# Resident down weights, smaller gate/up pieces, bf16 transposes and a bias moved off TensorE in a recurrent layer with gated MLP

## The chip, the cores and the metric

One Trainium2 chip, all 8 of its cores, one program. The metric is device time in microseconds (us), that of the slowest core; lower is better. Each core computes 4096 of the 32768 rows, alone: nothing is exchanged between cores.

## The reference

```python
xn = _layernorm(x, axis=-1)            # x: [2, 16384, 1024] f32
# recurrent branch
u  = einsum('bld,ed->ble', xn, W_in) + b_in
h_t = exp(lambda_log) * h_(t-1) + gamma * u_t        # scan over the sequence
s  = einsum('bld,ed->ble', h, W_out) + b_out + xn
# gated MLP, integer weights of scale 1/127, hidden 3072
hid = silu(xn @ wg.T) * (xn @ wu.T)
g  = silu(hid @ wd.T)
out = x + s * g
```

## The kernel before

Each core owns 4096 rows and computes 256 rows before them again (a warm-up for the scan). The rows go in tiles: tile 0 is the warm-up (only transposes, the W_in product and the scan), tiles 1 to 8 have 512 rows each. `D` is 1024 (8 blocks of 128: `NK`), the hidden size 3072 (24 blocks of 128: `NHC`).

The order of the work is written out by hand. `walk()` is run twice: the first time to number the semaphore increments that carry a mark, the second time to append operations (`O`), waits (`W`, on a mark) and drains (`DR`) to a list for each engine. Each engine plays its list in order. There is no planner.

TensorE's list for a tile (`tensor_tile`, L233 to L339) is, in this order:

- **T**: 32 transposes of 128x128 blocks of the normalized rows `xnb` (L245), four into each of 8 slabs, in PSUM banks 0 to 3. ScalarE (L364, even slabs) and VectorE (L418, odd slabs) copy the slabs to `xnbT` as bf16. Slab `kc` from 4 on waits for the copy of slab `kc - 4`.
- **U**: 8 groups of 8 matmuls of 512 columns (L264) with `winT`, into banks 0 and 1 in turn. ScalarE evicts each group with gamma and bias (L379), and VectorE scans it later (L425). The first group waits for slab copies 4 and 5 (its bank and the next) and then for each slab.
- **gate/up**: 24 blocks `c`, each of 8 gate matmuls (L287) and 8 up matmuls (L295) of 512 columns; ScalarE takes silu of the gate (L390), VectorE multiplies it with the up product (L458). The weights come in 12 pieces of 1 MB (two blocks each) into two buffers `wgubuf`; SyncE's queue issues a load (L504) when the last matmul on that buffer is done. Every run of a row inside a piece is 1 KB.
- **S**: 8 groups `b`. Each group begins with a matmul of one row, `ones_sb` times `bout_bf`, that puts b_out into the bank (L310), then 8 matmuls of 512 columns with `woutT` (L315), in banks 0 and 1 in turn. VectorE adds `xnb` (L471, mark `sevac`) into `s_sb`; group `b` waits for eviction `b - 2`.
- **down**: four row blocks `m` in the order 1, 0, 2, 3, each 48 matmuls of 512 columns with `wdfull` (L333), in banks 2m and 2m+1. ScalarE takes silu (L348).

VectorE, after the last gate/up product of the tile, copies the scan's carry (L435), waits for the previous tile's `comb`, does the eight evictions L471, and then the statistics of the next tile (`lnchain`, L185 to L197). ScalarE writes the next tile's `xnb` (L226, f32) during down.

GpSimd's list (`gpsimd_tile`): for each half row block `b` a product and a sum into `xbuf` (L527, L531), each followed by a drain; a store of 512 KB after every second one (L542). After row block 0 it waits for the tile's last down matmul and issues the load of the whole `wdfull` for the next tile (L513, four loads of 1.5 MB); after the last store it waits for it and issues the x load of the tile after next (L139, 2 MB).

At the start SyncE's queue issues: the first half of tile 0's x (L145), three small tables (L150), the second half, tile 1's x (2 MB, L139), five small tables with `bout` and `ones` (L156), then the first gate/up pieces. GpSimd's queue issues `winT` (f32 in memory, bf16 on the chip), waits for it, then `woutT`, `wdfull` and tile 2's x. TensorE waits for all tables before its first transpose (L169, L170). VectorE's list is: statistics of tile 0, a product that needs the tables (L406), statistics of tile 1, slab copies of tile 0. ScalarE's list has the root for tile 1 (L210), which needs those statistics, ahead of tile 0's slab copies too.

Of the kernel before, what the change touches and what calls it, by code (L numbers as in the profile page):

```python
# [10 lines left out]
F32 = mybir.dt.float32  # L11
BF16 = mybir.dt.bfloat16
# [9 lines left out]
NGU = H // 256  # L22
WARM = 256
QINV = 1.0 / 127.0
NSETUP_G = 16 * 2
NSETUP_A = 16 * 3
NSETUP_S = 16 * 5
# [36 lines left out]
def build_nc():  # L64
# [11 lines left out]
    bout_h = di("bout", [1, D])  # L76
    mask_h = di("mask", [128, 1])
    ident_h = di("ident", [128, 128])
    ones_h = di("ones1", [1, 128], BF16)
# [7 lines left out]
    wgubuf = [sb(f"wgubuf{i}", [128, NK * 512], BF16) for i in range(2)]  # L87
    wdfull = sb("wdfull", [128, NHC * D], BF16)
    xbuf = [sb(f"xbuf{i}", [128, 4 * D], F32) for i in range(2)]
    xnb = sb("xnb", [128, 4 * D], F32)  # L90
# [32 lines left out]
    for s in ("s_x0", "s_x1", "s_out0", "s_out1", "s_wgu0", "s_wgu1",  # L123
              "s_wdf", "s_setg", "s_sets", "s_t", "s_v", "s_a", "s_g",
              "s_xh0", "s_xh1", "s_xh2", "s_seta"):
        sems[s] = ctx.enter_context(nc.semaphore(s))
# [3 lines left out]
    def walk():  # L130
# [17 lines left out]
        x0_half(0, "s_xh0")  # L148
        for src, dst in ((eps_h, eps_sb), (ll_h, ll_sb), (ident_h, ident_sb)):
            O("sync", lambda eng, s=src, d=dst: eng.dma_start(d[:, :], s[:, :]),  # L150
              inc="s_seta", n=16)
        x0_half(1, "s_xh1")
        x_load(1, engine="sync", sem="s_xh2")
        for src, dst in ((gam_h, gam_sb), (bin_h, bin_sb), (bout_h, bout_sb),
                         (mask_h, mask_sb), (ones_h, ones_sb)):
            O("sync", lambda eng, s=src, d=dst: eng.dma_start(d[:, :], s[:, :]),  # L156
              inc="s_sets", n=16)
        src_w = win_t.rearrange("(kc p) e -> p kc e", p=128)
        dst_w = winT[:, :].rearrange("p (kc e) -> p kc e", e=D)
        O("gpsimd", lambda eng, s=src_w, d=dst_w: eng.dma_start(d, s),  # L160
          inc="s_setg", n=16, mark=("wcast", 0))
        W("gpsimd", mark=("wcast", 0))
# [70 lines left out]
        def tensor_tile(k):  # L233
# [5 lines left out]
            for kc in range(NK):  # L239
                if kc >= 4:  # L240
                    W("tensor", mark=("Tevac", k, kc - 4))
                elif k >= 2:
                    W("tensor", mark=("dsilu", k - 1, kc))
                for j in range(jw):
                    O("tensor", lambda eng, kc=kc, j=j: eng.transpose(  # L245
                        pb[kc % 4][:, j * 128:(j + 1) * 128],
                        xnb[:, j * D + kc * 128: j * D + kc * 128 + 128],
                        ident_sb[:, :]),
                        inc=None if j < jw - 1 else "s_t",
                        mark=None if j < jw - 1 else ("T", k, kc))  # L250
# [22 lines left out]
            for g in range(NGU):  # L273
                G = (k - 1) * NGU + g
                W("tensor", mark=("wgu", G))
                for cc in range(2):
                    c = 2 * g + cc
                    gb = 2 + 2 * (c % 2)
                    ub = 3 + 2 * (c % 2)
                    if c >= 2:  # L280
                        W("tensor", mark=("gsilu", k, c - 2))
                        W("tensor", mark=("gumul", k, c - 2))
                    elif k >= 2:
                        W("tensor", "s_a",
                          mark=("dsilu", k - 1, 3 if c == 0 else 5))
                    for kc in range(NK):
                        O("tensor", lambda eng, g=g, cc=cc, kc=kc, gb=gb: eng.matmul(  # L287
                            pb[gb][:, 0:512],
                            wgubuf[g % 2][:, kc * 512 + cc * 128: kc * 512 + cc * 128 + 128],
                            xnbT[:, kc * T:(kc + 1) * T],  # L290
                            start=(kc == 0), stop=(kc == NK - 1)),
                            inc=None if kc < NK - 1 else "s_t",
                            mark=None if kc < NK - 1 else ("gmm", k, c))
                    for kc in range(NK):
                        O("tensor", lambda eng, g=g, cc=cc, kc=kc, ub=ub: eng.matmul(  # L295
                            pb[ub][:, 0:512],
                            wgubuf[g % 2][:, kc * 512 + 256 + cc * 128: kc * 512 + 256 + cc * 128 + 128],
                            xnbT[:, kc * T:(kc + 1) * T],
                            start=(kc == 0), stop=(kc == NK - 1)),
                            inc=None if kc < NK - 1 else "s_t",  # L300
                            mark=None if kc < NK - 1 else ("umm", k, c))
# [4 lines left out]
            for b in range(8):  # L306
                m, n = b // 2, b % 2
                if b >= 2:
                    W("tensor", mark=("sevac", k, b - 2))
                O("tensor", lambda eng, b=b, n=n: eng.matmul(  # L310
                    pb[b % 2][:, 0:512], ones_sb[0:1, :],
                    bout_bf[0:1, n * 512:(n + 1) * 512],
                    start=True, stop=False))
                for kc in range(NK):
                    O("tensor", lambda eng, b=b, m=m, n=n, kc=kc: eng.matmul(  # L315
                        pb[b % 2][:, 0:512],
                        hTb[:, kc * T + m * 128: kc * T + m * 128 + 128],
                        woutT[:, kc * D + n * 512: kc * D + n * 512 + 512],
                        start=False, stop=(kc == NK - 1)),
                        inc=None if kc < NK - 1 else "s_t",  # L320
                        mark=None if kc < NK - 1 else ("S", k, b))
            W("tensor", mark=("gumul", k, NHC - 1))
            W("tensor", mark=("gsilu", k, NHC - 1))
            W("tensor", mark=("wdload", k))
# [27 lines left out]
        def scalar_tile(k):  # L352
# [9 lines left out]
            for kc in range(0, NK, 2):  # L362
                W("scalar", mark=("T", k, kc))
                O("scalar", lambda eng, kc=kc, tw=tw: eng.copy(  # L364
                    xnbT[:, kc * T: kc * T + tw], pb[kc % 4][:, 0:tw]),
                    inc="s_a", mark=("Tevac", k, kc))
# [34 lines left out]
        def vector_tile(k):  # L401
# [14 lines left out]
            for kc in range(1, NK, 2):  # L416
                W("vector", mark=("T", k, kc))
                O("vector", lambda eng, kc=kc, tw=tw: eng.tensor_copy(  # L418
                    xnbT[:, kc * T: kc * T + tw], pb[kc % 4][:, 0:tw]),
                    inc="s_v", mark=("Tevac", k, kc))  # L420
# [47 lines left out]
            for b in range(8):  # L468
                m, n = b // 2, b % 2
                W("vector", mark=("S", k, b))  # L470
                O("vector", lambda eng, b=b, m=m, n=n: eng.tensor_tensor(  # L471
                    s_sb[:, m * D + n * 512: m * D + n * 512 + 512],
                    pb[b % 2][:, 0:512],
                    xnb[:, m * D + n * 512: m * D + n * 512 + 512], ALU.add),
                    inc="s_v", mark=("sevac", k, b))
# [17 lines left out]
        def sync_tile(k):  # L493
            if k == 0:
                return
            for g in range(NGU):
                G = (k - 1) * NGU + g
                if G >= 2:
                    k2, g2 = (G - 2) // NGU + 1, (G - 2) % NGU
                    W("sync", mark=("umm", k2, 2 * g2 + 1))  # L500
                src = wgu_t[:, g * 512:(g + 1) * 512].rearrange(
                    "(kc p) h -> p kc h", p=128)
                dst = wgubuf[G % 2][:, :].rearrange("p (kc h) -> p kc h", h=512)
                O("sync", lambda eng, s=src, d=dst: eng.dma_start(d, s),  # L504
                  inc=f"s_wgu{G % 2}", n=16, mark=("wgu", G))

# [9 lines left out]
        def gpsimd_tile(k):  # L516
            if k == 0:
                wd_load(1)
# [5 lines left out]
            for b in ((2, 3, 0, 1, 4, 5, 6, 7) if k < NT else (2, 0, 4, 6)):  # L524
# [12 lines left out]
                if b % 2 == 1 or k == NT:  # L537
# [18 lines left out]
        W("scalar", "s_sets", value=NSETUP_S)  # L556
        O("scalar", lambda eng: eng.copy(bout_bf[:, :], bout_sb[:, :]),
          inc="s_a", mark=("setupA",))
        DR("scalar")

        for k in range(NT + 1):
# [4 lines left out]
            gpsimd_tile(k)  # L566
        W("gpsimd", mark=("store", NT))
# [43 lines left out]
def make_in_maps(inputs):  # L611
# [16 lines left out]
            [np.ascontiguousarray(wg.T).reshape(D, NGU, 256),  # L628
             np.ascontiguousarray(wu.T).reshape(D, NGU, 256)],
# [36 lines left out]
```

How the kernel before makes its waits and increments, by code:

```python
    def play(eng, name):  # L575
        for item in sc.ops[name]:
            if item[0] == "op":
                _, make, inc, n = item
                ins = make(eng)
                if inc is not None:
                    ins.then_inc(sems[inc], n)
            else:
                _, sem, v = item
                eng.wait_ge(sems[sem], v)
```

## Time and profile before

| | us |
|---|---|
| median of 3 runs | 1372.25 |
| lowest, highest run | 1368.17, 1405.78 |
| profiled execution, span of the slowest core (core 0) | 1370.4 |
| spans of the 8 cores | 1355.9 to 1370.4 |
| TensorE busy in the span | 1294.2 |

The span runs from the first to the last instruction of a core; no time of its own is listed for the profiled execution, so its span stands for it. PE is TensorE's matmuls, PEld its weight loads, DVE VectorE, ACT ScalarE, POOL GpSimd, SP SyncE; a name with q is that engine's sequencer, which also issues DMAs. L12 is line 12 of the kernel. Releasers of waits are inferred from semaphore events. `<-` reads "written from", and in waits "waited for".

### The profile page before, as it was taken

Reading aid. Unit: us, or ns where it says so; the run is one execution under the profiler, and the core shown is the slowest. Engines: PE = TensorE matmul, PEld = TensorE weight load, DVE = VectorE, ACT = ScalarE, POOL = GpSimd, SP = SyncE. Lnnn points to the kernel's source line nnn. Section 1 sums busy time; section 2 is a strip of 40 time slices with the busy share of each in tenths; the row PEclk is TensorE's granted clock in tenths of the full one; section 3 lists DMA queues with packets and bytes.
Section 4 is the critical chain, followed back from the end, with each engine's and each line's share of the span. In section 5 each row is a group of like instructions: output and inputs, shape, how many; then the busy total and the mean of one; then the engine's idle time right before and its main releaser. Section 6 shows DMA issues by size and latency. Waiting matters only on the chain.

```text
span 1370.4 us, 15875 instructions; the slowest of 8 cores (1355.9 to 1370.4 us)
## 1 busy us (share of the span) xinstructions
PE 1294.2 (94%) x6032; PEld 588.9 (43%) x6032; DVE 347.0 (25%) x566; ACT 289.9 (21%) x437; POOL 198.9 (15%) x197
## 2 busy tenths in 40 slices
PE   0699999999998999989999899999999999999997
PEld 0444445444453445434454344544445444454443
DVE  1423321223112240123301233022320334012322
ACT  2521123110231112311222112221123110231100
POOL 0000021300312003210042001330031300331002
PEclk9999999999999999999999999999999999999999
DMA  9954405753067410865127640366306652065301
GB/s 209 249 159 154 123 16 176 220 173 93 31 215 219 150 62 31 261 200 153 32 62 248 203 150 14 112 229 213 123 19 189 220 160 90 31 220 178 124 1 62
DMA packets 124782, 190.90 MB, mean 139 GB/s; under 512 B 3491, under 2 KB 101923, under 8 KB 124708
## 3 DMA queue, kind: packets, MB, share of 16 engines
q1 hardware_dynamic: 101524, 103.90, 24.5%
q0 software_dynamic: 23184, 85.99, 20.2%
q8 instruction: 50, 0.82, 0.2%
q14 instruction: 24, 0.20, 0.1%
HBM read 177.29 MB, written 16.78 MB: 142 GB/s over the span
## 4 chain that ended last, share of the span: by engine, by line
PE 87%; DMA 10%; issue 1%; DVE 1%; ACT 0%; SPq 0%; ACTq 0%; DVEq 0%; POOL 0%; POOLq 0%
PE pb L333 24%; PE pb L287 21%; PE pb L295 21%; PE pb L315 9%; PE pb L264 9%; DMA wgubuf<-wgu_t 8%; PE pb L245 2%; DMA ones_sb<-ones 2%; PE pb L310 1%; DVE stats L185 0%; ACT xnb L226 0%; SPq L156 0%; ACT guT L379 0%; DVE xbuf L486 0%; ACT L230 0%
## 5 line engine op out<-in xcount | busy, mean ns | idle before, releaser
L287 PE MATMUL pb<-xnbT,wgubuf 128*128 128x512 bf16 x1536 | 367.0, 383 | 24.9 <-DMA wgubuf<-wgu_t 23.1
L295 PE MATMUL pb<-xnbT,wgubuf 128*128 128x512 bf16 x1536 | 363.7, 380 | 0.0
L333 PE MATMUL pb<-wdfull,hbT 128*128 128x512 bf16 x1536 | 332.8, 379 | 0.0
L458 DVE SCALAR_TENSOR_TENSOR hbT<-pb,siluT 128x512 bf16<-128x512 f32 x192 | 132.8, 692 | 597.7 <-PE pb L295 597.7
L287 PEld LDWEIGHTS pb<-xnbT,wgubuf 128*128 128x128 bf16 x1536 | 149.0, 98 | 214.4 <-issue 41.1
L390 ACT ACTIVATE siluT<-pb 128x512 bf16<-128x512 f32 x192 | 114.6, 597 | 567.3 <-PE pb L287 561.1
L295 PEld LDWEIGHTS pb<-xnbT,wgubuf 128*128 128x128 bf16 x1536 | 150.5, 98 | 182.8 <-issue 2.6
L333 PEld LDWEIGHTS pb<-wdfull,hbT 128*128 128x128 bf16 x1536 | 150.1, 98 | 181.4
L527 POOL TENSOR_TENSOR gslab<-gslab,s_sb 128x512 bf16<-128x512 bf16 x60 | 70.9, 1181 | 812.5 <-ACT gslab L348 805.4
L264 PE MATMUL pb<-xnbT,winT 128*128 128x512 bf16 (+1 forms) x576 | 122.1, 374 | 4.0 <-ACT guT L379 4.0
L315 PE MATMUL pb<-woutT,guT 128*128 128x512 bf16 x512 | 121.6, 381 | 0.0
L531 POOL TENSOR_TENSOR xbuf<-xbuf,gslab 128x512 f32<-128x512 f32 x60 | 74.8, 1247 | 180.0 <-issue 176.0
L264 PEld LDWEIGHTS pb<-xnbT,winT 128*128 128x128 bf16 x576 | 57.5, 100 | 65.4 <-issue 4.7
L418 DVE CAST xnbT<-pb 128x512 bf16<-128x512 f32 (+1 forms) x36 | 23.6, 662 | 242.9 <-PE pb L245 242.7
L425 DVE TENSOR_TENSOR_SCAN guT<-lam_sb,carry,guT 128x512 bf16<-128x512 f32 x64 | 82.7, 1292 | 0.0
L245 PE MATMUL pb<-ident_sb,xnb 128*128 128x128 f32 x272 | 33.8, 282 | 39.4 <-DMA ones_sb<-ones 32.5
L315 PEld LDWEIGHTS pb<-woutT,guT 128*128 128x128 bf16 x512 | 44.8, 98 | 59.9 <-issue 14.5
L379 ACT ACTIVATE guT<-pb,bgam_sb,gam_sb 128x512 bf16<-128x512 f32 (+1 forms) x72 | 54.4, 756 | 57.1 <-PE pb L264 57.1
L471 DVE TENSOR_TENSOR s_sb<-pb,xnb 128x512 bf16<-128x512 f32 x64 | 44.3, 692 | 87.5 <-PE pb L315 87.5
L348 ACT ACTIVATE gslab<-pb 128x512 bf16<-128x512 f32 x64 | 33.9, 601 | 91.4 <-PE pb L333 66.3
L210 ACT ACT_TABLE_LOAD x9 | 11.5, 1283 | 194.9 <-DVE mv L190 194.9
L364 ACT CAST xnbT<-pb 128x512 bf16<-128x512 f32 (+1 forms) x36 | 20.1, 561 | 149.9 <-PE pb L245 149.9
(29 smaller groups left out, 242.4 us busy)
## 6 DMA issues: line engine op xcount, KB each, us to landing
wgubuf<-wgu_t SPq DMA_DIRECT2D x96, 1024.0 KB, 5.8
wdfull<-wd_t POOLq DMA_DIRECT2D x32, 1536.0 KB, 18.7
out<-xbuf POOLq DMA_DIRECT2D x32, 512.0 KB, 3.0
xbuf<-xe POOLq DMA_DIRECT2D x7, 2048.0 KB, 13.1
winT<-win_t POOLq DMA_DIRECT2D x1, 2048.0 KB, 30.3
xbuf<-xe SPq DMA_DIRECT2D x1, 2048.0 KB, 26.0
woutT<-wout_t POOLq DMA_DIRECT2D x1, 2048.0 KB, 18.8
xbuf<-xe SPq DMA_DIRECT2D x2, 512.0 KB, 8.6
```

The costliest lines, as they stand in the source:

```text
L245: O("tensor", lambda eng, kc=kc, j=j: eng.transpose(pb[kc % 4][:, j * 128:(j + 1) * 128], xnb[:, j * D + kc * 128: j * D + kc * 128 + 128] ...
L264: O("tensor", lambda eng, ec=ec, kc=kc, tw=tw: eng.matmul(pb[ec % 2][:, 0:tw], winT[:, kc * D + ec * 128: kc * D + ec * 128 + 128], xnbT[: ...
L287: O("tensor", lambda eng, g=g, cc=cc, kc=kc, gb=gb: eng.matmul(pb[gb][:, 0:512], wgubuf[g % 2][:, kc * 512 + cc * 128: kc * 512 + cc * 128 ...
L295: O("tensor", lambda eng, g=g, cc=cc, kc=kc, ub=ub: eng.matmul(pb[ub][:, 0:512], wgubuf[g % 2][:, kc * 512 + 256 + cc * 128: kc * 512 + 25 ...
L315: O("tensor", lambda eng, b=b, m=m, n=n, kc=kc: eng.matmul(pb[b % 2][:, 0:512], hTb[:, kc * T + m * 128: kc * T + m * 128 + 128], woutT[:, ...
L333: O("tensor", lambda eng, c=c, m=m, n=n: eng.matmul(pb[2 * m + n][:, 0:512], hbT[:, c * T + m * 128: c * T + m * 128 + 128], wdfull[:, c * ...
L379: O("scalar", lambda eng, ec=ec, tw=tw: eng.activation(guT[:, ec * T: ec * T + tw], pb[ec % 2][:, 0:tw], AF.Identity, bias=bgam_sb[:, ec:e ...
L390: O("scalar", lambda eng, c=c: eng.activation(siluT[c % 2][:, :], pb[2 + 2 * (c % 2)][:, 0:512], AF.Silu, scale=QINV), inc="s_a", mark=("g ...
L425: eng.tensor_tensor_scan(hTb[:, ec * T: ec * T + tw], lam_sb[:, ec:ec + 1].broadcast_to([128, tw]), guT[:, ec * T: ec * T + tw], init, ALU ...
L458: O("vector", lambda eng, c=c: eng.scalar_tensor_tensor(hbT[:, c * T:(c + 1) * T], pb[3 + 2 * (c % 2)][:, 0:512], QINV, siluT[c % 2][:, :] ...
L527: O("gpsimd", lambda eng, b=b, m=m, n=n: eng.tensor_mul(gslab[b % 4][:, :], gslab[b % 4][:, :], s_sb[:, m * D + n * 512: m * D + n * 512 + ...
L531: O("gpsimd", lambda eng, b=b, m=m, n=n, p=p: eng.tensor_add(xbuf[p][:, m * D + n * 512: m * D + n * 512 + 512], xbuf[p][:, m * D + n * 51 ...
```

## The change

- **Down weights**: `wdfull` is loaded once, ahead of tile 1. The wait for the last down matmul and the four loads go out of GpSimd's list in tiles 1 to 7.
- **Gate/up pieces**: 24 pieces of 512 KB (one block each, gate and up side by side) into four buffers; the weights are laid out anew in memory, and every run of a row inside a piece is 512 B. A load is issued when the up matmuls four pieces earlier are done.
- **Start**: both halves of tile 0's x go first, then all tables, then tile 1's x. `bout` is now a table of 128x1024 f32 (512 KB). The first gate/up pieces wait for tile 1's x; `woutT` waits for it too; `wdfull` waits for `woutT`.
- **Transposes**: `xnb`, the identity and the slabs in PSUM are bf16.
- **Bias and residual**: the bias matmul L310 goes. VectorE computes, once for each row block (four times in a tile), `resid = xbuf * rstd + bout` over 128x1024 f32, drains, and the eviction becomes `s = (psum + negmr) + resid` in place of `psum + xnb`.
- At the end GpSimd also waits for the store of tile 7.

```diff
-    wgubuf = [sb(f"wgubuf{i}", [128, NK * 512], BF16) for i in range(2)]
+    wgubuf = [sb(f"wgubuf{i}", [128, NK * 256], BF16) for i in range(NWB)]
-    xnb = sb("xnb", [128, 4 * D], F32)
+    xnb = sb("xnb", [128, 4 * D], BF16)
+    resid = [sb(f"resid{i}", [128, D], F32) for i in range(2)]
...
         x0_half(0, "s_xh0")
+        x0_half(1, "s_xh1")
         for src, dst in ((eps_h, eps_sb), (ll_h, ll_sb), (ident_h, ident_sb)):
...
-        x0_half(1, "s_xh1")
-        x_load(1, engine="sync", sem="s_xh2")
         for src, dst in ((gam_h, gam_sb), (bin_h, bin_sb), (bout_h, bout_sb),
-                         (mask_h, mask_sb), (ones_h, ones_sb)):
+                         (mask_h, mask_sb)):
...
+        x_load(1, engine="sync", sem="s_xh2")
...
-        W("gpsimd", mark=("wcast", 0))
+        W("sync", mark=("x", 1))
...
+        W("gpsimd", mark=("wcast", 0))
+        W("gpsimd", mark=("x", 1))
...
                     O("tensor", lambda eng, kc=kc, j=j: eng.transpose(
-                        pb[kc % 4][:, j * 128:(j + 1) * 128],
+                        pb[kc % 4][:, :].bitcast(BF16)[:, j * 128:(j + 1) * 128],
...
-                O("tensor", lambda eng, b=b, n=n: eng.matmul(
-                    pb[b % 2][:, 0:512], ones_sb[0:1, :],
-                    bout_bf[0:1, n * 512:(n + 1) * 512],
-                    start=True, stop=False))
...
+                if n == 0:
+                    O("vector", lambda eng, m=m, p=k % 2: eng.scalar_tensor_tensor(
+                        resid[m % 2][:, :], xbuf[p][:, m * D:(m + 1) * D],
+                        rstd4[:, m:m + 1], bout_sb[:, :], ALU.mult, ALU.add))
+                    DR("vector")
                 W("vector", mark=("S", k, b))
-                O("vector", lambda eng, b=b, m=m, n=n: eng.tensor_tensor(
+                O("vector", lambda eng, b=b, m=m, n=n: eng.scalar_tensor_tensor(
                     s_sb[:, m * D + n * 512: m * D + n * 512 + 512],
-                    pb[b % 2][:, 0:512],
-                    xnb[:, m * D + n * 512: m * D + n * 512 + 512], ALU.add),
+                    pb[b % 2][:, 0:512], negmr4[:, m:m + 1],
+                    resid[m % 2][:, n * 512: n * 512 + 512], ALU.add, ALU.add),
...
-            for g in range(NGU):
-                G = (k - 1) * NGU + g
-                if G >= 2:
-                    k2, g2 = (G - 2) // NGU + 1, (G - 2) % NGU
-                    W("sync", mark=("umm", k2, 2 * g2 + 1))
+            for c in range(NHC):
+                G = (k - 1) * NHC + c
+                if G >= NWB:
+                    k2, c2 = (G - NWB) // NHC + 1, (G - NWB) % NHC
+                    W("sync", mark=("umm", k2, c2))
...
             if k == 0:
+                W("gpsimd", mark=("wcast", 1))
                 wd_load(1)
...
-                    if m == 0 and k < NT:
-                        W("gpsimd", mark=("down_m", k, 3))
-                        wd_load(k + 1)
```

## Rows read from the trace of the kernel before

**Rows 1.** The page: head and TensorE's busy time (us, share, instructions).

```profile
span 1370.4 us, 15875 instructions; the slowest of 8 cores (1355.9 to 1370.4 us)
...
PE 1294.2 (94%) x6032; PEld 588.9 (43%) x6032; DVE 347.0 (25%) x566; ACT 289.9 (21%) x437; POOL 198.9 (15%) x197
```

**Rows 2.** The page: the chain that ended last, shares by engine.

```profile
PE 87%; DMA 10%; issue 1%; DVE 1%; ACT 0%; SPq 0%; ACTq 0%; DVEq 0%; POOL 0%; POOLq 0%
```

**Rows 3.** Windows of tile 2: T with U, then S; last: clock, DMA share, GB/s.

```profile
217.78:235.08 17.30, 17.30 (x97) 9.66 (x96) 2.77 (x4) 9.63 (x15) 4.46 (x5) 1.00 0.78 236
...
323.32:340.53 17.21, 17.21 (x74) 6.46 (x74) 6.11 (x16) 0.00 (x0) 0.00 (x0) 1.00 0.20 62
```

**Rows 4.** Windows of the eight gate/up stages: tile 1, tile 4, the sum.

```profile
75.25:159.14 83.89, 83.46 (x386) 37.06 (x383) 25.45 (x31) 15.11 (x25) 0.00 (x0) 1.00 0.46 141
...
562.21:652.67 90.46, 85.37 (x386) 37.50 (x383) 25.44 (x31) 15.11 (x25) 11.92 (x10) 0.98 0.60 187
...
sum 696.81, PE 671.88 PEld 298.54 DVE 204.62 ACT 120.84 POOL 76.92; mean PE 83.99 PEld 37.32 DVE 25.58 ACT 15.11 POOL 9.61
```

**Rows 5.** Waits of the whole span: total us, times, longest us.

```profile
PE pb L287 <- DMA wgubuf<-wgu_t: 23.1, 17, 2.8
```

**Rows 6.** Chain in order of time, TensorE's pieces: start us, us, what.

```profile
75.25 1.73 PE pb L287 x8
...
161.29 0.32 PE pb L310
161.61 1.83 PE pb L315 x8
...
217.78 3.49 PE pb L245 x32
...
280.04 3.04 PE pb L287 x8
```

**Rows 7.** DMA from 290 to 323 us: queue's packets, MB, share of 16 engines.

```profile
q1 hardware_dynamic: 5197, 5.24, 51.6%
```

**Rows 8.** DMA issues of the whole span: KB each, median us to landing.

```profile
wgubuf<-wgu_t SPq DMA_DIRECT2D x96, 1024.0 KB, 5.8
...
xbuf<-xe POOLq DMA_DIRECT2D x7, 2048.0 KB, 13.1
```

**Rows 9.** Timeline of GpSimd in tile 2: start us, us, operation [idle before].

```profile
222.16 1.15 POOL L527 TENSOR_TENSOR gslab<-gslab,s_sb 128x512 bf16<-128x512 bf16 x1 [0.45 <-ACT gslab L348]
243.49 1.51 POOL L531 TENSOR_TENSOR xbuf<-xbuf,gslab 128x512 f32<-128x512 f32 x1 [20.18 <-issue]
...
265.98 0.75 POOL L139 DMA_DIRECT2D xbuf<-xe  x1 [7.93 <-DMA out<-xbuf]
```

**Rows 10.** Groups by form: busy us, mean ns of one, idle before.

```profile
L471 DVE TENSOR_TENSOR s_sb<-pb,xnb 128x512 bf16<-128x512 f32 x64 | 44.3, 692 | 87.5 <-PE pb L315 87.5
...
L418 DVE CAST xnbT<-pb 128x512 bf16<-128x512 f32 x32 | 22.0, 692 | 241.9 <-PE pb L245 241.7 <-issue 0.2
...
L364 ACT CAST xnbT<-pb 128x512 bf16<-128x512 f32 x32 | 18.7, 585 | 148.6 <-PE pb L245 148.6
...
L486 DVE TENSOR_TENSOR xbuf<-xbuf,gslab 128x512 f32<-128x512 f32 x4 | 6.3, 1575 | 0.3
```

**Rows 11.** Timeline of VectorE where S begins in tile 1.

```profile
160.10 0.58 DVE L435 CAST carry<-guT 128x1 f32<-128x1 bf16 x8
...
161.40 0.69 DVE L471 TENSOR_TENSOR s_sb<-pb,xnb 128x512 bf16<-128x512 f32 x1 [0.72 <-PE pb L315]
```

**Rows 12.** Timeline of the start: VectorE, then ScalarE.

```profile
32.36 0.17 DVE L406 TENSOR_TENSOR bgam_sb<-bin_sb,gam_sb 128x8 f32<-128x8 f32 x1 [12.51 <-DMA ones_sb<-ones]
...
39.76 0.62 ACT L364 CAST xnbT<-pb 128x256 bf16<-128x256 f32 x2
```

**Rows 13.** DMA of the first 32 us: both queues, issues to landing.

```profile
q0 software_dynamic: 1040, 2.10, 49.2%
q1 hardware_dynamic: 2753, 4.31, 45.2%
...
xbuf<-xe SPq DMA_DIRECT2D x1, 2048.0 KB, 26.0
```

More of the change, by code:

```diff
@@ L21 @@
 NHC = H // 128
-NGU = H // 256
 WARM = 256
+NWB = 4
 QINV = 1.0 / 127.0
@@ L26 @@
 NSETUP_A = 16 * 3
-NSETUP_S = 16 * 5
+NSETUP_S = 16 * 4
 class Sched:
@@ L75, in build_nc @@
     bin_h = di("bin", [128, NK])
-    bout_h = di("bout", [1, D])
+    bout_h = di("bout", [128, D])
     mask_h = di("mask", [128, 1])
-    ident_h = di("ident", [128, 128])
-    ones_h = di("ones1", [1, 128], BF16)
+    ident_h = di("ident", [128, 128], BF16)
     out_h = nc.dram_tensor("out", [NT * T, D], F32, kind="ExternalOutput").ap()
@@ L108, in build_nc @@
     bgam_sb = sb("bgam_sb", [128, NK], F32)
-    bout_sb = sb("bout_sb", [1, D], F32)
-    bout_bf = sb("bout_bf", [1, D], BF16)
+    bout_sb = sb("bout_sb", [128, D], F32)
     mask_sb = sb("mask_sb", [128, 1], F32)
-    ident_sb = sb("ident_sb", [128, 128], F32)
-    ones_sb = sb("ones_sb", [1, 128], BF16)
+    ident_sb = sb("ident_sb", [128, 128], BF16)
     eps_h = di_eps = nc.dram_tensor("epsv", [128, 1], F32,
@@ L124, in build_nc @@
               "s_wdf", "s_setg", "s_sets", "s_t", "s_v", "s_a", "s_g",
-              "s_xh0", "s_xh1", "s_xh2", "s_seta"):
+              "s_xh0", "s_xh1", "s_xh2", "s_seta", "s_wgu2", "s_wgu3", "s_win"):
         sems[s] = ctx.enter_context(nc.semaphore(s))
@@ L160, in walk @@
         O("gpsimd", lambda eng, s=src_w, d=dst_w: eng.dma_start(d, s),
[L161 to L162 removed]
+          inc="s_win", n=16, mark=("wcast", 0))
+        W("sync", mark=("x", 1))
         src_w2 = wout_t.rearrange("(kc p) e -> p kc e", p=128)
         dst_w2 = woutT[:, :].rearrange("p (kc e) -> p kc e", e=D)
+        W("gpsimd", mark=("wcast", 0))
+        W("gpsimd", mark=("x", 1))
         O("gpsimd", lambda eng, s=src_w2, d=dst_w2: eng.dma_start(d, s),
@@ L272, in tensor_tile @@
                 return
-            for g in range(NGU):
-                G = (k - 1) * NGU + g
+            for c in range(NHC):
+                G = (k - 1) * NHC + c
                 W("tensor", mark=("wgu", G))
[L276 to L301, printed above, removed]
@@ new lines, in tensor_tile @@
+                gb = 2 + 2 * (c % 2)
+                ub = 3 + 2 * (c % 2)
+                if c >= 2:
+                    W("tensor", mark=("gsilu", k, c - 2))
+                    W("tensor", mark=("gumul", k, c - 2))
+                elif k >= 2:
+                    W("tensor", "s_a",
+                      mark=("dsilu", k - 1, 3 if c == 0 else 5))
+                for kc in range(NK):
+                    O("tensor", lambda eng, G=G, kc=kc, gb=gb: eng.matmul(
+                        pb[gb][:, 0:512],
+                        wgubuf[G % NWB][:, kc * 256: kc * 256 + 128],
+                        xnbT[:, kc * T:(kc + 1) * T],
+                        start=(kc == 0), stop=(kc == NK - 1)),
+                        inc=None if kc < NK - 1 else "s_t",
+                        mark=None if kc < NK - 1 else ("gmm", k, c))
@@ L302, in tensor_tile @@
+                for kc in range(NK):
+                    O("tensor", lambda eng, G=G, kc=kc, ub=ub: eng.matmul(
+                        pb[ub][:, 0:512],
+                        wgubuf[G % NWB][:, kc * 256 + 128: kc * 256 + 256],
+                        xnbT[:, kc * T:(kc + 1) * T],
+                        start=(kc == 0), stop=(kc == NK - 1)),
+                        inc=None if kc < NK - 1 else "s_t",
+                        mark=None if kc < NK - 1 else ("umm", k, c))
             if k == 1:
@@ L318, in tensor_tile @@
                         woutT[:, kc * D + n * 512: kc * D + n * 512 + 512],
-                        start=False, stop=(kc == NK - 1)),
+                        start=(kc == 0), stop=(kc == NK - 1)),
                         inc=None if kc < NK - 1 else "s_t",
@@ L323, in tensor_tile @@
             W("tensor", mark=("gsilu", k, NHC - 1))
-            W("tensor", mark=("wdload", k))
+            W("tensor", mark=("wdload", 1))
             for m in (1, 0, 2, 3):
@@ L364, in scalar_tile @@
                 O("scalar", lambda eng, kc=kc, tw=tw: eng.copy(
-                    xnbT[:, kc * T: kc * T + tw], pb[kc % 4][:, 0:tw]),
+                    xnbT[:, kc * T: kc * T + tw],
+                    pb[kc % 4][:, :].bitcast(BF16)[:, 0:tw]),
                     inc="s_a", mark=("Tevac", k, kc))
@@ L418, in vector_tile @@
                 O("vector", lambda eng, kc=kc, tw=tw: eng.tensor_copy(
-                    xnbT[:, kc * T: kc * T + tw], pb[kc % 4][:, 0:tw]),
+                    xnbT[:, kc * T: kc * T + tw],
+                    pb[kc % 4][:, :].bitcast(BF16)[:, 0:tw]),
                     inc="s_v", mark=("Tevac", k, kc))
@@ L495, in sync_tile @@
                 return
-            for g in range(NGU):
-                G = (k - 1) * NGU + g
-                if G >= 2:
-                    k2, g2 = (G - 2) // NGU + 1, (G - 2) % NGU
-                    W("sync", mark=("umm", k2, 2 * g2 + 1))
-                src = wgu_t[:, g * 512:(g + 1) * 512].rearrange(
+            for c in range(NHC):
+                G = (k - 1) * NHC + c
+                if G >= NWB:
+                    k2, c2 = (G - NWB) // NHC + 1, (G - NWB) % NHC
+                    W("sync", mark=("umm", k2, c2))
+                src = wgu_t[:, c * 256:(c + 1) * 256].rearrange(
                     "(kc p) h -> p kc h", p=128)
-                dst = wgubuf[G % 2][:, :].rearrange("p (kc h) -> p kc h", h=512)
+                dst = wgubuf[G % NWB][:, :].rearrange("p (kc h) -> p kc h", h=256)
                 O("sync", lambda eng, s=src, d=dst: eng.dma_start(d, s),
-                  inc=f"s_wgu{G % 2}", n=16, mark=("wgu", G))
+                  inc=f"s_wgu{G % NWB}", n=16, mark=("wgu", G))
         def wd_load(k):
@@ L555, in walk @@
         O("scalar", lambda eng: eng.activation(lam_sb[:, :], ll_sb[:, :], AF.Exp))
-        W("scalar", "s_sets", value=NSETUP_S)
-        O("scalar", lambda eng: eng.copy(bout_bf[:, :], bout_sb[:, :]),
-          inc="s_a", mark=("setupA",))
         DR("scalar")
@@ L566, in walk @@
             gpsimd_tile(k)
+        W("gpsimd", mark=("store", NT - 1))
         W("gpsimd", mark=("store", NT))
@@ L627, in make_in_maps @@
         "wgu_t": np.ascontiguousarray(np.concatenate(
-            [np.ascontiguousarray(wg.T).reshape(D, NGU, 256),
-             np.ascontiguousarray(wu.T).reshape(D, NGU, 256)],
+            [np.ascontiguousarray(wg.T).reshape(D, NHC, 128),
+             np.ascontiguousarray(wu.T).reshape(D, NHC, 128)],
             axis=2).reshape(D, 2 * H)).astype(bf),
@@ L634, in make_in_maps @@
         "bin": np.ascontiguousarray(b_in.reshape(NK, 128).T),
-        "bout": np.ascontiguousarray(b_out.reshape(1, D)),
-        "ident": np.eye(128, dtype=np.float32),
-        "ones1": np.ones((1, 128), dtype=bf),
+        "bout": np.ascontiguousarray(np.broadcast_to(b_out.reshape(1, D), (128, D))),
+        "ident": np.eye(128, dtype=np.float32).astype(bf),
         "epsv": np.full((128, 1), 1e-5, dtype=np.float32),
```

## The prediction

> **What bounds the kernel now.** I read the head of the page and the busy times first: TensorE is busy 1294.2 of 1370.4 us [rows 1]. The chain that ended last says the same with one addition: 87% TensorE, 10% DMA [rows 2]. So time can be won in two ways only: TensorE's work gets shorter, or the DMA in the chain gets out of its way. VectorE's and ScalarE's busy shares buy nothing by themselves.
>
> The windows by stage then show where the stages stand. In tile 2, T with U takes 17.30 us and S 17.21, each with TensorE busy from end to end at a granted clock of 1.00, so these stages shorten only with their instructions [rows 3]. Gate/up differs. It holds 48 groups of 8 matmuls, and a group takes 1.73 us where nothing disturbs it [rows 6], so a clean stage is 48 x 1.73 = 83.0 us. Tile 1 needs 83.89, tile 4 90.46, and the eight together 696.81 [rows 4]. That is 32.4 us over 8 x 83.0 = 664.4. The waits name the cause: the gate matmuls waited 17 times for `wgubuf`, 23.1 us in all [rows 5]. The other 9.3 us are groups that run slowly after a wait (3.04 us at 280.04 in place of 1.73 [rows 6], in a stage whose mean clock is below 1.00) and short gaps.
>
> Why the pieces come late: a piece of 1 MB is asked for when its buffer is free and is needed one piece of work later, 4 x 1.73 = 6.9 us. Landing takes 5.8 us at the median [rows 8]. The slack is 1.1 us, and any other transfer eats it. The x load of tile 2 is issued at 265.98 [rows 9], and the piece behind it is the late one at 280.04.
>
> **Gate/up pieces and down weights.** With four buffers a piece of 512 KB is asked for when the block four back is done, three blocks ahead of its use: 3 x 3.45 = 10.4 us. Even the landing time of a whole present piece, 5.8 us, leaves 4.6 us. GpSimd's down loads go away too. They held more than the DMA: in tile 2 the sum L531 comes 20.18 us after the product before it, behind a drain that follows those loads [rows 9]. So stores and x load will be issued some 20 us earlier, about when gate/up begins.
>
> The x load stays and still meets the gate/up loads. In a stretch with gate/up loads alone, 5197 packets took 51.6% of 16 engines in 33 us: 52.4 ns for a packet of 1 KB [rows 7]. At that price for each KB, an x load (2 MB, packets of 4 KB) is 32 packets of 210 ns on each engine, and if the engines take packets from the two queues in turn, it lasts 32 x (210 + 26) = 7.6 us, in which half a piece of gate/up comes in against the 2.2 pieces that TensorE uses up. The lead of three pieces covers nearly all of that; I leave 0.7 us a tile. Gain: 32.4 - 8 x 0.7 = 26.8 us. Bounds: 32.4 if all waits go, and below nothing if a 512 B packet costs more than I assume (rivals).
>
> That assumption is the step with the least support: no transfer of size in this trace has packets of 512 B. By bytes one costs 26 ns, by count 52.4. I take a value near 26, as the 1 KB packets and the 4 KB ones of the start (below, 215 ns) cost the same for each byte within 3%. The Trainium skill speaks against the change here: "DMA: Bandwidth & Descriptors" (Bandwidth, "Measured (HBM→SBUF ...)") wants DMAs of at least 1 MiB for 75% of peak, and its "Why small descriptors are slow" adds a fixed 3 cycles to each packet's beats. By the second, an estimate is 19/35 of 52.4, 28 ns instead of 26, and my sum stays; no run here shows it yet.
>
> **S without the bias matmul.** A group now is a bias matmul of 0.32 us and 8 matmuls of 1.83 us [rows 6], 2.15 in all, 17.2 a stage [rows 3]. Without it I take 1.73 for the 8, as in gate/up: 13.8 a stage. VectorE must now keep up. Its eviction reads PSUM plus one more operand as before and takes 0.69 [rows 10]. The new `resid` over 1024 columns has no row; bounds are 1.2 us (twice the 512 columns of L471's 0.69, less a fixed part that is paid once) and 3.15 us (twice L486, whose two operands are f32 in SBUF too, at 1.575 [rows 10], but which runs beside GpSimd in the tail). I take 1.2, since GpSimd has nothing to do during S [rows 3].
>
> Then I step through tile 1. S begins at 159.14, the carry ends at 160.68 [rows 11], `resid` 0 at 162.0, evictions 0 and 1 at 162.75 and 163.45. Group 2 waits for the first of these and begins at 162.85 in place of 162.6: 0.25 us lost once. From there a row block gives TensorE 3.46 us and VectorE 1.2 + 0.1 + 2 x 0.69 = 2.7, so the evictions stay ahead. S is 14.1 us, the gain 3.1 a tile, 24.8 in all. Bounds: 3.4 a tile, and with `resid` at 3.15 us the same steps put the end of group 7 at 177.6, S at 18.4: 1.2 us a tile lost. The carried wait on `comb` of the tile before is no new one, and the next tile's statistics only start earlier, with 41 us of down to hide in.
>
> **bf16 transposes.** T is 3.49 us for 32, 109 ns each [rows 6]. How fast bf16 ones are no row shows; faster than 109 by at most all of it, and slower is excluded as the same columns are read in half the bytes. But the copies take over: ScalarE needs 585 ns for a slab [rows 10], U's first group needs its third copy (slab 4), so U can't begin before about 0.45 + 3 x 0.585 = 2.2 us. VectorE's slab 7 ends near 3.4, and U's first group asks for it at 2.4 + 7 x 0.22 = 3.9, in time. I take U's begin at 2.4, and 0.1 lost where group 2 of U waits for its eviction behind four silus: gain 1.0 a tile, 8 us. Bounds 0 and 1.3. The skill's "TensorE: Matmul & The Clock Gate" ("Back-to-back issue gap") gives about 81 ns for a matmul of 128 columns among weight loads; by it 32 take an estimated 2.6 us and the gain would be 0.9.
>
> **Start.** TensorE's first transposes wait for tables that land at 32.3 us, behind tile 1's x in the queue. But tile 0's slab copies come at 39.76, behind tile 1's statistics on VectorE and its root on ScalarE [rows 12], and these need tile 1's x. So what counts is when that x lands: 3.4 + 26.0 = 29.4 before [rows 13], after which the tables cost another 3 us. Now `bout`'s 128 packets of 4 KB come ahead of it, 896 in all, one for one against `winT`'s. A `winT` packet took 0.492 x 16 x 32 / 1040 = 242 ns [rows 13]; for x's I take 215 (what q1's 45.2% leaves for its 768 big packets after some 1000 gate/up packets at 52 and the small ones at 20). 896 x (215 + 242) / 16 = 25.6 us, and with some 4 us before the stream is under way x lands near 30 instead of statistics beginning at 32.7: 2 us gained, bounds -2 and 7. The late `woutT` and `wdfull` are needed 130 us later. The first gate/up pieces have 40 us.
>
> **Sum.** 26.8 + 24.8 + 8 + 2 = 61.6; 1370.4 - 61.6 = 1308.8. The median of the runs lies 1.9 above the profiled span, so I forecast 1310 us. The likeliest case's own range, from the bounds of T, S, start and the leftover waits, is 1294 to 1328.
>
> **Rivals.**
> - *The packet's count is what costs.* At 52.4 ns a piece is 64 packets an engine, 3.35 us of DMA for 3.45 of work. Four pieces are in the buffers when gate/up begins; the other 20 come after the first 3.45 us, beside 3 MB of x and stores (10 us at rows 7's price). The stage is 3.45 + 20 x 3.35 + 10 + 2.4 (landing less transfer) + 3.45 = 86.3 against my 83.7: 1310 + 8 x 2.6 = 1331 us. For it: the equal price for each byte is shown from 1 KB up only. Against it: the DMA share in tile 1 is 0.46 [rows 4], so more than half is free.
> - *Slower: TensorE becomes bound by gate/up transfers.* By the same line the stage is 19.3 + 20p with p us for a piece. The other gains are used up from a stage of 91.5 us, p = 3.61, that is 56 ns for a 512 B packet; at 62 ns the stage is 98.7 and the time 1310 + 8 x 15 = 1430 us. For it: half the run length in memory on all eight cores at once. Against it: a short packet would have to cost more than one twice as long.
> - *VectorE becomes the bound of S* by a `resid` of 3.15 us: S 18.4, 1310 + 8 x 4.3 = 1345 us. For it L486; against it GpSimd's rest in S.
> - *The loads don't come sooner*, because contention and not depth holds them: the 26.8 us stay, 1337 us. Against it: tile 1, without an x load in its later part, is within 0.9 us of clean.
>
> **How the numbers follow.** Forecast 0.60, packet count 0.19, waits that stay 0.07, VectorE 0.08, slower 0.06. From 1292 (a little under the first case's end) to 1346 (which takes in three rivals) leaves out about 0.1. Two per cent of the median is 27 us, what a measurement of this kernel can tell; faster means under 1345. The first three cases and a part of the fourth lie there, 0.84; the rest of the fourth and dearer mixes 0.10; slower 0.06.
>
> **What would show it.** Right: gate/up windows of 83 to 85 us with waits for `wgubuf` near nothing, 8-matmul pieces of L315's successor at 1.73, S windows near 14, the eight T pieces near 2.4, x of tile 1 landing near 30. Wrong: a DMA share above 0.9 through gate/up, a `resid` far over 1.2 us with S groups waiting for VectorE, U waiting for slab copies past 3 us, or a start that ends later than before.

## The result and the profile after

The changed kernel takes 1321.66 us at the median (1320.68 to 1330.01, 4 runs) against 1371.2 for the kernel before (4 runs too). The ratio is 0.9655, with a 95% interval of 0.962 to 0.969: 47 us gained. An execution in which one die shows a lower granted clock than the other is left out of the ratios, and of the median of the run with the early `resid` below. The forecast was 1310, the range 1292 to 1346. The profiled execution, whose slowest core is core 1 now, has a span of 1319.5 us, 50.9 under that of before. The page's head, busy times and chain:

```profile
span 1319.5 us, 16063 instructions; the slowest of 8 cores (1304.5 to 1319.5 us)
...
PE 1251.8 (95%) x5968; PEld 575.2 (44%) x5968; DVE 379.0 (29%) x598; ACT 287.5 (22%) x436; POOL 168.1 (13%) x169
...
PE 89%; DMA 5%; DVE 3%; issue 1%; ACT 1%; SPq 0%; DVEq 0%; ACTq 0%; POOL 0%; POOLq 0%
```

DMA's share of the chain halves [rows 2], and VectorE's goes from 1% to 3%. The windows by stage say where the 50.9 us come from. First T with U and S of tile 2; then gate/up of tiles 1, 6 and 8, and the sum of all eight:

```profile
215.79:232.12 16.33, 15.96 (x97) 8.10 (x95) 1.70 (x4) 9.44 (x15) 9.83 (x9) 1.00 0.09 34
316.38:330.94 14.56, 13.97 (x65) 6.18 (x64) 11.29 (x20) 0.00 (x0) 0.00 (x0) 1.00 0.13 37
...
72.08:159.79 87.71, 84.54 (x386) 37.90 (x384) 25.44 (x31) 15.11 (x25) 0.00 (x0) 0.98 0.63 186
...
857.50:944.39 86.89, 84.89 (x387) 38.01 (x385) 25.43 (x31) 15.11 (x25) 1.35 (x2) 0.98 0.60 170
...
1172.70:1255.59 82.89, 82.89 (x386) 37.59 (x384) 25.44 (x31) 15.11 (x25) 0.60 (x1) 1.00 0.47 134
sum 677.24, PE 667.56 PEld 301.00 DVE 203.51 ACT 120.90 POOL 8.68; mean PE 83.44 PEld 37.62 DVE 25.44 ACT 15.11 POOL 1.09
```

| part | forecast | measured | from |
|---|---|---|---|
| gate/up | 26.8 | 19.6 | 696.81 - 677.24 |
| S | 24.8 | 21.2 | 8 x (17.21 - 14.56) |
| T with U | 8 | 7.8 | 8 x (17.30 - 16.33) |
| start | 2 | 2.2 | gate/up of tile 1 begins at 72.08 in place of 75.25, less one tile's 0.97 |

They add up to 50.8. The waits of the whole span show what is left: 6.4 us for pieces on this core (on the other cores 0 to 6.0), and one wait in each S:

```profile
PE pb L285 <- DMA wgubuf<-wgu_t: 6.4, 4, 3.2
...
PE pb L309 <- DVE s_sb L472: 4.9, 8, 0.7
...
PE pb L285 <- DVE hbT L454: 3.2, 3, 1.2
```

The last row is late pieces too: these waits lie in tiles 2, 4 and 5 beside the x load, each ends 0.35 us after a piece landed (the others 0.34 to 0.39), and the product that it names is of the block just before, while TensorE's list waits for the one two blocks back. With late x loads (below) they are gone. So the pieces cost this core 9.6 us of waits.

S of tile 2 in the chain in order of time (start us, us, what), and the groups by form of what is new:

```profile
316.55 0.69 DVE hbT L454
...
318.08 1.29 DVE resid L467
...
319.52 0.76 DVE s_sb L472
320.28 0.14 issue
320.42 10.52 PE pb L309 x48
```

```profile
L472 DVE SCALAR_TENSOR_TENSOR s_sb<-pb,negmr,resid 128x512 bf16<-128x512 f32 x64 | 47.3, 750 | 23.9 <-PE pb L309 20.3 <-issue 1.2
...
L467 DVE SCALAR_TENSOR_TENSOR resid<-xbuf,rstd,bout_sb 128x1024 f32<-128x1024 f32 x32 | 40.9, 1278 | 1.4 <-issue 1.4
...
L413 DVE COPY xnbT<-pb 128x512 bf16<-128x512 bf16 x32 | 13.4, 424 | 237.3 <-PE pb L245 236.6 <-issue 0.2
```

Two groups of S take 3.45 us from 316.38, to 319.83; the third begins at 320.42, when the first eviction is out. So S loses 0.59 us in a tile. The chain's VectorE share is larger, because from 316.55 to 320.28 us the chain follows VectorE and not the two groups beside it.

### The profile page after: what moved, and what is told of

Its sections match the earlier page's. It is cut to its first block, busy times and chain, and to the rows that moved or that the text cites. A ratio compares the mean times of both kernels' runs of the same rounds, so it can differ in the third digit from the quotient of the medians.

```text
span 1319.5 us, 16063 instructions; the slowest of 8 cores (1304.5 to 1319.5 us)
## 1 busy us (share of the span) xinstructions
PE 1251.8 (95%) x5968; PEld 575.2 (44%) x5968; DVE 379.0 (29%) x598; ACT 287.5 (22%) x436; POOL 168.1 (13%) x169
## 3 DMA queue, kind: packets, MB, share of 16 engines
q1 hardware_dynamic: 201504, 104.39, 28.4%
## 4 chain that ended last, share of the span: by engine, by line
PE 89%; DMA 5%; DVE 3%; issue 1%; ACT 1%; SPq 0%; DVEq 0%; ACTq 0%; POOL 0%; POOLq 0%
PE pb L327 25%; PE pb L285 24%; PE pb L293 24%; PE pb L264 9%; PE pb L309 6%; DMA wgubuf<-wgu_t 3%; DMA xbuf<-xe 2%; PE pb L245 1%; DVE resid L467 1%; DVE hbT L454 1%; DVE s_sb L472 0%; DVE carry L431 0%; ACT xnbT L358 0%; DVE stats L185 0%; ACT xnb L226 0%
## 5 line engine op out<-in xcount | busy, mean ns | idle before, releaser
L309 PE MATMUL pb<-woutT,guT 128*128 128x512 bf16 x512 | 113.1, 379 | 4.9 <-DVE s_sb L472 4.9
L413 DVE COPY xnbT<-pb 128x512 bf16<-128x512 bf16 (+1 forms) x36 | 14.5, 409 | 237.9 <-PE pb L245 237.0
L309 PEld LDWEIGHTS pb<-woutT,guT 128*128 128x128 bf16 x512 | 49.5, 98 | 67.2 <-issue 8.6
L533 POOL TENSOR_TENSOR xbuf<-xbuf,gslab 128x512 f32<-128x512 f32 x60 | 69.2, 1154 | 29.8 <-issue 25.9
L245 PE MATMUL pb<-ident_sb,xnb 128*128 128x128 bf16 x272 | 19.5, 224 | 40.2 <-DMA mask_sb<-mask 22.6
L472 DVE SCALAR_TENSOR_TENSOR s_sb<-pb,negmr,resid 128x512 bf16<-128x512 f32 x64 | 47.3, 750 | 23.9 <-PE pb L309 20.3
L358 ACT COPY xnbT<-pb 128x512 bf16<-128x512 bf16 (+1 forms) x36 | 18.7, 563 | 141.8 <-PE pb L245 140.8
## 6 DMA issues: line engine op xcount, KB each, us to landing
xbuf<-xe POOLq DMA_DIRECT2D x7, 2048.0 KB, 11.8
winT<-win_t POOLq DMA_DIRECT2D x1, 2048.0 KB, 24.8
```

The source lines that it names most:

```text
L309: O("tensor", lambda eng, b=b, m=m, n=n, kc=kc: eng.matmul(pb[b % 2][:, 0:512], hTb[:, kc * T + m * 128: kc * T + m * 128 + 128], woutT[:, ...
L472: O("vector", lambda eng, b=b, m=m, n=n: eng.scalar_tensor_tensor(s_sb[:, m * D + n * 512: m * D + n * 512 + 512], pb[b % 2][:, 0:512], ne ...
L533: O("gpsimd", lambda eng, b=b, m=m, n=n, p=p: eng.tensor_add(xbuf[p][:, m * D + n * 512: m * D + n * 512 + 512], xbuf[p][:, m * D + n * 51 ...
```

## The experiments

All ratios are to the kernel before on the same chip. The first four runs had one chip; the changed kernel run again, the late x loads, the early `resid` and all three together had a second; the other four runs had a third.

**The down weights loaded once, alone.** Edit, on the kernel before:

```diff
-            W("tensor", mark=("wdload", k))
+            W("tensor", mark=("wdload", 1))
...
-                    if m == 0 and k < NT:
-                        W("gpsimd", mark=("down_m", k, 3))
-                        wd_load(k + 1)
```

> The kernel before with one edit: the down weights are loaded once. Theory A (pieces are late because a 1 MB piece is asked for only 6.9 us ahead and lands in 5.8): GpSimd's 20 us drain goes and the x load comes some 20 us earlier, but stores and x load still make pieces late; the waits for wgubuf fall from 23.1 us to 10 to 18, the time by 5 to 13 us, to 1358 to 1366. Rival B (the 6 MB down load is what makes them late): waits under 4 us, 25 us or more gained, 1346 or less.

Measured: 1.0015 [0.9984, 1.0045], nothing gained. The waits of the slowest core, then the x load that GpSimd issues in tile 2, then the chain from there:

```profile
PE pb L287 <- DMA wgubuf<-wgu_t: 23.8, 6, 4.9
```

```profile
237.94 0.76 POOL L139 DMA_DIRECT2D xbuf<-xe  x1 [2.98 <-DMA out<-xbuf]
```

```profile
240.95 11.36 DMA wgubuf<-wgu_t
252.31 0.35 issue
252.66 3.57 PE pb L287 x8
256.24 2.58 PE pb L295 x8
```

44 MB less are moved, and the waits are 23.8 us as before, but 6 in place of 17 [rows 5]: one in each of the tiles 2 to 7, in which an x load is issued. (On the eight cores they are 14.3 to 23.8 us, against 11.4 to 23.1 before.) The drain of 20 us had held the x load back to 265.98 [rows 9]; without it the x load comes at 237.94, and the next 1 MB piece takes 11.36 us to land with 6.9 us of lead. Rival B falls. A had the cause, but its 10 to 18 us of waits and its gain missed: all the waits came back.

**Four buffers of 512 KB, alone; then both edits on the loads; then the two edits on the computing** (each the part of the diff above, on the kernel before).

> The kernel before with one edit: pieces of 512 KB in four buffers; the down weights are still loaded in every tile. Theory A (depth): waits for wgubuf under 6 us, gate/up stages near 84 us, 20 to 27 us gained, 1344 to 1351. Rival B (the down load): waits stay above 12 us, under 10 us gained. Rival C (512 B packets cost as much as those of 1 KB): DMA share of gate/up above 0.85, nothing gained or a loss.

> The kernel before with both edits on the loads (four buffers of 512 KB, down weights once), start and the rest as before. Theory A: 20 to 28 us gained, at most 5 more than with the pieces alone; tile 1's gate/up near 84 us, as the start order is the old one. Rival B: as much as with the down edit alone.

> The kernel before with the two edits on the computing (bf16 transposes; bias and residual on VectorE, so no bias matmul), loads and start order as before. By the stages of the changed kernel: 8 x (17.30 - 16.33) + 8 x (17.20 - 14.56) = 29 us less TensorE path, about 2 us lost at the start as bout's 512 KB sits behind tile 1's x: 1342 to 1346. Rival: the shorter stages leave the loads less time, and waits for wgubuf grow above 28 us; under 20 us gained, above 1351.

Measured: pieces alone 0.9896 [0.9823, 0.9969], with waits of 3.0 to 9.5 us a core (A: under 6; B: above 12) and a DMA share of 0.57 and 0.73 in tiles 1 and 2 (C: above 0.85); both 0.9929 [0.9891, 0.9966], with 0.4 to 8.1; the computing 0.9811 [0.9701, 0.992], with 9.5 to 16.5. By these ratios the depth alone gives 14 us, and the down edit adds nothing that can be told from it. The 20 us and more that A asked for weren't reached in time, though most waits went; by the width of the intervals the shares of the two load edits are rough. The computing gives 26 us, as its stages promised (27 to 29), and its waits did not grow.

**Depth undone in the changed kernel, and the reload put back into it.**

```diff
-    wgubuf = [sb(f"wgubuf{i}", [128, NK * 256], BF16) for i in range(NWB)]
+    wgubuf = [sb(f"wgubuf{i}", [128, NK * 512], BF16) for i in range(2)]
...
```

(the loads, waits and matmuls go back to pieces of two blocks with it)

> The changed kernel with two buffers of 1 MB for gate/up in place of four of 512 KB. Theory A (the depth is what the loads gain): the six long waits of the run with the down edit alone come back, 14 to 24 us of waits, 14 to 25 us more, 1335 to 1346. Rival B (the shorter T and S or the start order give the loads room): within 8 us of 1321.

```diff
-            W("tensor", mark=("wdload", 1))
+            W("tensor", mark=("wdload", k))
...
+                    if m == 0 and k < NT:
+                        W("gpsimd", mark=("down_m", k, 3))
+                        wd_load(k + 1)
```

> The changed kernel with the down weights loaded in every tile again (four loads behind the tile's last down matmul, as before). Theory A (with a lead of three pieces the reload is hidden in T and U; loading once gains almost nothing in time): within 5 us of the changed kernel, 1317 to 1326. Rival B (the reload takes the bytes that the pieces need): 10 us or more, above 1331.

Two buffers: 0.9817 [0.9788, 0.9845] against 0.9661 [0.961, 0.9711] of the changed kernel run again (below), 21 us more. The waits of its slowest core:

```profile
PE pb L287 <- DMA wgubuf<-wgu_t: 28.0, 8, 6.0
```

On all cores they are 17.3 to 28.0 us. That is A's case, and B falls: shorter stages and the new start give the loads no room, the depth does (with it went the size of a piece). The reload: 0.9682 [0.9652, 0.9712], 3 us more by the ratios, which overlap; by the medians of two chips 11 us, and the waits rise to 7.2 to 19.3 us a core. So loading once shortens the waits beside four buffers; what that is worth in time isn't settled, and neither A nor B is excluded.

**What is left: x load, first resid, runs of 4 KB.** The changed kernel ran again as their base.

> The changed kernel as it is, as the base for the three runs beside it: 0.963 to 0.969 of the kernel before, near 1321 us.

Measured: 0.9661, 1321.24 us; waits 3.3 to 12.5 us a core (0 to 6.4 in the first profile of the same kernel).

```diff
                 W("gpsimd", mark=("store", k))
+                W("gpsimd", mark=("umm", k + 1, 19))
                 x_load(k + 2)
```

(and the same wait, on block 19 of tile 1, ahead of tile 2's x load)

> The changed kernel, with each x load issued only when the up matmuls of block 19 of a tile are done (that of tile 2 in tile 1), so that no x load shares the queues with gate/up pieces that are needed soon. Theory A (what is left of the waits is the x load taking turns with the pieces, and in tile 1 with the down weights): every gate/up stage of tiles 2 to 7 within 0.5 us of 82.9, waits for wgubuf left in tile 1 alone, 4 to 9 us less than the changed kernel, 1312 to 1317. Rival: the waits come from reads of all eight cores and stay; under 2 us. Third: the x load now lands late, and the statistics of the next tile or its first transposes wait.

Measured: 0.9567 [0.9524, 0.9609], 1308.98 us, 12.3 less than the base beside it, more than A asked for. No core waits for a piece at all. Tile 1's gate/up as a window, clean like the rest:

```profile
73.76:156.66 82.90, 82.90 (x386) 37.55 (x384) 25.44 (x31) 15.11 (x25) 0.76 (x1) 1.00 0.59 169
```

So every late piece that was left is the x load's doing, in tile 1 too: the down weights alone, still landing as it begins, delay nothing. The rivals fall.

```diff
+                if c == NHC - 1:
+                    O("vector", lambda eng, p=k % 2: eng.scalar_tensor_tensor(
+                        resid[0][:, :], xbuf[p][:, 0:D],
+                        rstd4[:, 0:1], bout_sb[:, :], ALU.mult, ALU.add))
                 W("vector", mark=("umm", k, c))
...
-                if n == 0:
+                if n == 0 and m > 0:
```

> The changed kernel, with the first resid of each tile computed inside gate/up, ahead of the last product of block 23, in place of after the carry. Theory: the wait of group 2 of S for the first eviction (0.59 us, in the chain with the carry and 1.28 us of resid) goes: S 13.9 us in place of 14.56, 8 x 0.65 = 5 us less than the changed kernel, 1316. Rival: S is bound by VectorE's pace in its later groups too (2.8 of 3.46 us a row block), then less than 2 us.

Measured: 0.959 [0.9548, 0.9631], 1313.66 us, 7.6 less than the base, of which the eight S stages are 8 x (14.56 - 13.81) = 6.0. The rival falls. S in its chain is one piece without a gap, 64 matmuls in 8 x 1.73:

```profile
314.99 13.81 PE pb L309 x64
```

```diff
-                src = wgu_t[:, c * 256:(c + 1) * 256].rearrange(
-                    "(kc p) h -> p kc h", p=128)
+                src = wgu_t[c * 128:(c + 1) * 128, :]
...
```

(the weights lie in memory block by block, 4 KB to a partition)

> The changed kernel, with the gate/up weights laid out so that a piece is one run of 4 KB in each partition; loads, buffers and order as they are. Theory A (the queues take turns packet by packet, so beside the x load's 4 KB packets one of 512 B moves an eighth of the bytes): with packets of one size the pieces get half the bytes, the waits of tiles 2 to 7 nearly go, 3 to 9 us less than the changed kernel, 1312 to 1318. Rival B (bytes are shared evenly, or the cores' reads collide in memory): within 2 us of 1321.

Measured: 0.9542 [0.9518, 0.9565], 1313.12 us: 8 less than the base by the medians, 16 by the ratios, and 14 less than the run with the other start (next), which had the same chip; waits 0 to 3.8 us a core. Rival B falls. Both queues beside an x load (packets, MB, share of 16 engines), when both are under way, in the changed kernel from 868 to 872 us, then with runs of 4 KB from 865 to 870:

```profile
q0 software_dynamic: 328, 1.34, 86.6%
q1 hardware_dynamic: 301, 0.15, 12.9%
```

```profile
q0 software_dynamic: 191, 0.77, 50.6%
q1 hardware_dynamic: 186, 0.70, 43.9%
```

The time is A's, and the trace bears its reason out: in both runs about one packet of gate/up goes for each of the x load. With 512 B that is 10% of the bytes, near A's eighth, and with 4 KB it is 48%. In its first 3 us or so the x load goes nearly alone, with either run length (80 packets against 25 from 866 to 868 us in the changed kernel); why isn't shown. Over the whole span the pieces also cost less engine time (q1 25.7% of 1312 us in place of 28.4% of 1320). How much of the shorter waits each of the two gives isn't separated.

```diff
-        W("gpsimd", mark=("x", 1))
         O("gpsimd", lambda eng, s=src_w2, d=dst_w2: eng.dma_start(d, s),
...
-                W("gpsimd", mark=("wcast", 1))
                 wd_load(1)
```

> The changed kernel without two waits of GpSimd's queue at the start: woutT doesn't wait for tile 1's x, and the down weights don't wait for woutT. Theory A (tile 1's late piece comes from the down weights and tile 2's x, pushed into its gate/up by that chain of waits): they land earlier, tile 1's gate/up is 83 to 85 us in place of 87.7, 2 to 5 us less, 1316 to 1319. Rival: tile 1's x or the first tables land later by as much, no change.

Measured: 0.9651 [0.9599, 0.9703], 1327.26 us on its chip, no change. Tile 1's long wait is gone and its gate/up takes 83.37 us, as A said; a gap of 0.33 us is left at its third block:

```profile
78.22 1.73 PE pb L292 x8
79.94 0.33 issue
80.27 1.89 PE pb L284 x8
```

But the pieces beside the later x loads are as late as ever (1.1 to 9.9 us a core), and the slowest core sets the time. So A's 2 to 5 us missed; no run shows the later x that the rival gave as its reason to be the cause.

**All three together** (late x loads, early resid, runs of 4 KB).

> The changed kernel with late x loads, the early resid, and the gate/up weights laid out so that a piece is one run of 4 KB in each partition. Theory: the two gains add up, and tile 1's wait shrinks as a packet of gate/up now carries as much as one of the down weights: 10 to 16 us less than the changed kernel, 1305 to 1311. Rival: the runs of 4 KB bring nothing; 9 to 12 us from the other two.

Measured: 0.951 [0.9479, 0.9542], 1303.01 us (1302.09 to 1303.27), 18.2 less than the base, the best version here. The late x load and the early resid alone add to 19.9, so by that sum the runs of 4 KB bring nothing with no x load in the way: the rival's case, though above its 9 to 12 us. (The two without the runs of 4 KB were not run together.)

## Why the prediction was right

**Direction and time** were right, by the right steps. Two terms of the sum were mis-sized, both too good, 10.8 us together.

**Gate/up, 26.8 forecast, 19.6 measured.** The cause stands: two buffers bring the waits back and four take most of them. "I leave 0.7 us a tile" failed: 677.2 - 664.4 = 12.8 us stayed in place of 5.6. It stood on an x load of 7.6 us, which the lead of three pieces was to cover. The landing times (KB, median us), then the chain at tile 6's late piece and the window behind it:

```profile
wgubuf<-wgu_t SPq DMA_DIRECT2D x192, 512.0 KB, 4.1
...
xbuf<-xe POOLq DMA_DIRECT2D x7, 2048.0 KB, 11.8
...
xbuf<-xe SPq DMA_DIRECT2D x1, 2048.0 KB, 24.4
```

```profile
864.49 11.89 DMA wgubuf<-wgu_t
876.38 0.39 issue
876.77 3.22 PE pb L285 x8
879.99 2.08 PE pb L293 x8
```

```profile
876.00:882.00 6.00, 5.23 (x17) 2.12 (x18) 0.83 (x1) 0.60 (x1) 0.00 (x0) 0.72 0.62 167
```

An x load takes 11.8 us at the median to land, and the piece asked for beside it 11.9, over its lead of 10.4; TensorE waits 2.0 us for it. The packets are taken in turn, as I assumed (after the first 3 us), but I set the lead against the x load's stretch alone and left out the piece's own landing: 7.6 + 4.1 = 11.7 us, an estimate from the two numbers, is over the lead; that this is the whole of the miss was not tested. Then comes a second price that I had counted in the kernel before and not in what remains: the two groups after that wait take 5.30 us in place of 3.46, in a window with a mean granted clock of 0.72, so part of it at 1.2 of 2.4 GHz. Of what stayed, 9.6 us are waits for pieces, one beside each x load, and 3.5 are slow groups behind the two longest, in tiles 1 and 6. Tile 1 even got slower, 87.71 against 83.89 [rows 4]: the chain of waits at the start pushes tile 2's x load into its gate/up, while I wrote that late `woutT` and `wdfull` would cost nothing. They don't by themselves (late x loads); the x load queued behind them does.

**S, 24.8 forecast, 21.2 measured.** The bias matmul went and groups take 1.73. `resid` takes 1.278 where I took 1.2, the eviction 0.75 where I took 0.69, and VectorE's drains and waits put 0.15 to 0.17 us between its steps where I took 0.06 to 0.12. Group 2 waits 0.59 us and not 0.25; the early `resid` gives that back. The bound of 3.15 us for `resid`, from L486, was far off, and it rested on a misread row: the second operand of L486, `gslab`, is bf16, not f32. Beside no work of GpSimd, `resid` with two f32 operands costs about twice L471's 512 columns less a fixed part; why L486 takes 1.575 us isn't shown.

**T, 8 and 7.8.** The chain in tile 2:

```profile
215.79 0.24 PE pb L245 x4
...
216.84 1.09 PE pb L245 x16
217.93 0.21 issue
218.15 13.97 PE pb L264 x64
```

U begins 2.36 us after T (215.79 to 218.15), where I said 2.4, and for the reason given: the profile names ScalarE's third copy as what it waited for, though VectorE's copy of slab 5 ends within 0.1 us of it. Sixteen transposes take 1.09 us there, 68 ns each, less than the 81 that the Trainium skill's "TensorE: Matmul & The Clock Gate" ("Back-to-back issue gap") gives; the measurement decides.

**Start, 2 and 2.2.** Tile 1's x landed at 6.11 + 24.43 = 30.54 us, where I said 30.

**Rivals.** The packet's price was bounded by 26 and 52.4 ns. From 420 to 470 us gate/up loads ran alone:

```profile
q1 hardware_dynamic: 14934, 7.52, 53.2%
```

0.532 x 50 x 16 / 14934 = 28.5 ns for 512 B. Dearer for each byte, as the Trainium skill's "DMA: Bandwidth & Descriptors" ("Why small descriptors are slow") says, and at its estimate of 28. So neither the packet count nor the slower case came, whose points lay at 52 ns and at 56 or more. The rule of 1 MiB pieces on the same page of the Trainium skill would have spoken for the two buffers; here half the size and twice the count saved 21 us. VectorE bounded S only at its first group. "The loads don't come sooner" was wrong for the change as a whole, but holds to the letter for its down edit alone.

## What to carry to other kernels

Compare a load's lead (buffers ahead times work per buffer) with its landing time beside the largest other transfer, not alone: 10.4 us of lead met 11.8 and lost. A transfer with slack belongs where nothing urgent is in flight; the one wait that moves the x loads saved 12 us, more than the removal of 44 MB of loads, which alone only moved the collision. Beside a queue of long packets, a queue of short ones gets turns and not bytes: 10% of them with 512 B against 4 KB. When work goes from TensorE to VectorE, step through the first group after the hand-over with VectorE's gaps in, since that is where it is late.

## What the runs showed of the hardware that was not expected

VectorE copies a slab of 512 columns from bf16 PSUM in 424 ns, against 692 from f32 [rows 10]; ScalarE's copies stay at 588. And a wait of 4.9 us for a piece cost more than its length: in the run with the down edit alone the two groups after it took 3.57 and 2.58 us in place of 1.73 each, 2.7 us on top. Behind the waits of 3.2 us (tile 1) and 2.0 us (tile 6) of the changed kernel it was 1.6 and 1.8 us.
